# PSUM banks shared by two streams as a table names them, and the scaling of the 64-wide self-attention probabilities on GpSimd

### What is the reference?

```python
h = ln(x) * (1 + scale) + shift            # scale, shift from the conditioning
q, k, v = h @ Wq, h @ Wk, h @ Wv           # 16 heads; layer 2 rotates q and k
a = softmax(q @ k.T * head_dim ** -0.5)
x = x + (a @ v) @ Wo + bo
x = x + cross_attention(ln_mod(x), context)
x = x + feed_forward(ln_mod(x))            # glu-gelu, gelu(tanh), gelu, gelu
```

### Which lines change?

Two things change in the program, and both tables with them. The eight PSUM banks belong to nobody: `claim` takes the next digit of a table `BANKS`, in the order in which TensorE's steps are written, and the readers look the bank up by the label of the use. And the scaling of the probabilities of the 64-wide self-attention leaves VectorE's program for GpSimd's; VectorE keeps the reciprocal of the sums. The addition of the output bias on GpSimd goes behind the scaling of the first half of head pair 1 in those blocks. The `ORDER` strings of all five engines that have one are new; `sync` and the others still interleave two streams.

```diff
@@
 ORDER = dict(
-    tensor=("0001110000000001010000111110101101111000110000110110100110101001011010010110100101100010010101010000"
+    tensor=("0001110000000001001010010111010001011011101000101100101110000111100010010110101101100010111001001010"
...
+BANKS = (
+    "0123456732547742361061031063425730642041273473415260734152602571345360435207106572051431640135071231"
...
@@
+        banks = [ctx.enter_context(nc.psum_tensor(f"psum{i}", [P, 512], F32)) for i in range(8)]
+        place, reader, bank_order = {}, {}, iter(BANKS)
+
+        def bank(s, *label):
+
+            return banks[place[(s,) + label]]
...
-            b.bank = {n: ctx.enter_context(nc.psum_tensor(f"psum_{n}{s}", [P, 512], F32)) for n in ("A", "B", "T", "O")}
@@
-            def claim(name, sig, *label):
-
-                if name in reader:
-                    pe.wait_ge(*reader[name])
-                reader[name] = sig.at(*label)
-                return b.bank[name]
+            def claim(sig, *label):
+
+                i = int(next(bank_order))
+                if i in reader:
+                    pe.wait_ge(*reader[i])
+                reader[i] = sig.at(*label)
+                place[(s,) + label] = i
+                return banks[i]
@@ scores_by_rows
-                        banks = [claim("AB"[h2], b.act, k, "exp", p, h2) for h2 in range(2)]
+                        into = [claim(b.act, k, "exp", p, h2) for h2 in range(2)]
@@ turned (TensorE)
-                        T = claim("T", (b.act, b.dve)[h2], k, "pT", r, h2)
-                        pe.wait_ge(*b.dve.at(k, "norm", r, h2))
+                        T = claim((b.act, b.dve)[h2], k, "pT", r, h2)
+                        pe.wait_ge(*b.pool.at(k, "norm", r, h2))
@@ normalised (VectorE)
                         v.reciprocal(b.rs[:, c:c + 4], b.sums[:, c:c + 4]).then_inc(*b.dve.mark(k, "rsum", p))
-                        eng.wait_ge(*b.dve.at(k, "rsum", p))
-                        for h2 in range(2):
-                            for i in (2 * h2, 2 * h2 + 1):
-                                pr = b.p[:, p % 2, i * N:(i + 1) * N]
-                                last = v.tensor_scalar(pr, pr, b.rs[:, c + i:c + i + 1], None, ALU.mult)
-                            last.then_inc(*b.dve.mark(k, "norm", p, h2))
@@ gpsimd_program
+                if kind == "self" and hd == 64:
+                    for p in range(8):
+                        for h2 in range(2):
+                            yield
+                            eng.wait_ge(*b.dve.at(k, "rsum", p))
+                            for i in (2 * h2, 2 * h2 + 1):
+                                pr = b.p[:, p % 2, i * N:(i + 1) * N]
+                                last = g_.tensor_scalar(pr, pr, b.rs[:, p * 4 + i:p * 4 + i + 1], None, ALU.mult)
+                            last.then_inc(*b.pool.mark(k, "norm", p, h2))
+                            if p == 1 and h2 == 0:
+                                yield from add_bias()
+                else:
+                    yield from add_bias()
```

More of the change, by code:

```diff
@@ L109 @@
[L109 to L128, removed]
@@ L330, in _ @@
             def _(pe):
-                ps = S[0].bank["A"]
+                ps = banks[0]
                 pe.wait_ge(mods_loaded, 32)
@@ L351, in _ @@
                 m = mod_all[:, :, :].rearrange("p b j -> p j b")
-                nc.vector.tensor_tensor(m, S[0].bank["A"][:, 0:2 * NORMS * NB].rearrange("p (j b) -> p j b", b=NB),
+                nc.vector.tensor_tensor(m, banks[0][:, 0:2 * NORMS * NB].rearrange("p (j b) -> p j b", b=NB),
                                         vec("mod_bias", 0, 2 * NORMS).unsqueeze(2).broadcast_to([P, 2 * NORMS, NB]),
@@ L428, in tensor_program @@
                 yield
-                names, left, right, _ = fold_job(s, part)
+                left, right, _ = fold_job(s, part)
                 pe.wait_ge(fold_loaded, 16)
-                banks = [claim(names[u], (b.act, b.dve)[u], "fold", part, u) for u in range(2)]
+                into = [claim((b.act, b.dve)[u], "fold", part, u) for u in range(2)]
                 for c in range(4):
@@ L434, in tensor_program @@
                         rows = slice(64 * u, 64 * u + 64)
-                        last = mm(banks[u][0:CD, c * P:(c + 1) * P], left[rows, c, :], right[rows, c, :])
+                        last = mm(into[u][0:CD, c * P:(c + 1) * P], left[rows, c, :], right[rows, c, :])
                         if c == 3:
@@ L478, in tensor_program @@
                                     yield
-                                A = claim("AB"[half], b.dve, k, "k", half)
+                                A = claim(b.dve, k, "k", half)
                                 for u in range(2):
@@ L487, in tensor_program @@
                             yield
-                            B = claim("OT"[half], b.act, k, "v", half)
+                            B = claim(b.act, k, "v", half)
                             for u in range(2):
@@ L536, in project_values @@
                             yield
-                            A = claim("TO"[half] if rope else ("AT", "BO")[half][ti], b.act, k, "v", ti, half)
+                            A = claim(b.act, k, "v", ti, half)
                             mm(A[:, :], b.hT[:, ti * P:(ti + 1) * P], wv[:, half * 512:(half + 1) * 512])\
@@ L616, in scores @@
                             pe.wait_ge(*b.dve.at(k, "k_slot", x))
+                        into = [claim(b.dve, k, "max", x, ti, g) for g in range(4)]
                         for g in range(4):
-                            claim("ABTO"[g], b.dve, k, "max", x, ti, g)
-                        for g in range(4):
-                            mm(b.bank["ABTO"[g]][:, :], b.q8[quarter(g), x, ti * P:(ti + 1) * P],
+                            mm(into[g][:, :], b.q8[quarter(g), x, ti * P:(ti + 1) * P],
                                b.k8_slot[quarter(g), 2 * x:2 * x + 2, :]).then_inc(*b.pe.mark(k, "scores", x, ti, g))
@@ L635, in scores_by_keys @@
                         pe.wait_ge(*b.dve.at(k, "q_max", x))
+                        into = [claim(b.act, k, "exp", x, kt, g) for g in range(4)]
                         for g in range(4):
-                            claim("ABTO"[g], b.act, k, "exp", x, kt, g)
-                        for g in range(4):
-                            mm(b.bank["ABTO"[g]][:, :], b.k8[quarter(g), x, kt * P:(kt + 1) * P],
+                            mm(into[g][:, :], b.k8[quarter(g), x, kt * P:(kt + 1) * P],
                                b.q8_slot[quarter(g), 2 * x:2 * x + 2, :]).then_inc(*b.pe.mark(k, "scoresT", x, kt, g))
@@ L644, in values @@
                         yield
-                        A = claim("A", b.act, k, "heads", x)
+                        A = claim(b.act, k, "heads", x)
                         if x == 0:
@@ L674, in tensor_program @@
                     pe.wait_ge(*b.dve.at(k, "k"))
-                    banks = [claim("ABTO"[c], b.dve, k, "max", c) for c in range(4)]
+                    into = [claim(b.dve, k, "max", c) for c in range(4)]
                     for x in range(2):
@@ L679, in tensor_program @@
                                 rows = slice(64 * half, 64 * half + 64)
-                                last = mm(banks[2 * x + half][:, ti * N:(ti + 1) * N], b.q8[rows, x, ti * P:(ti + 1) * P],
+                                last = mm(into[2 * x + half][:, ti * N:(ti + 1) * N], b.q8[rows, x, ti * P:(ti + 1) * P],
                                           b.k8x_pair[rows, x, :, :])
@@ L692, in tensor_program @@
                     pe.wait_ge(*b.dve.at(k, "q_max"))
-                    banks = [claim("ABTO"[g], b.act, k, "exp", g) for g in range(4)]
+                    into = [claim(b.act, k, "exp", g) for g in range(4)]
                     for x in range(2):
                         for g in range(4):
-                            last = mm(banks[g][:, x * N:(x + 1) * N],
+                            last = mm(into[g][:, x * N:(x + 1) * N],
                                       b.k8x_pair[quarter(g), x, 2 * (g % 2):2 * (g % 2) + 2, :], b.q8[quarter(g), x, :])
@@ L700, in tensor_program @@
                     yield
-                    A = claim("A", b.act, k, "heads", 1)
+                    A = claim(b.act, k, "heads", 1)
                     pe.wait_ge(*b.dve.at(k, "v"))
@@ L721, in scores_by_rows @@
                                 r0 = 64 * h2
-                                last = mm(banks[h2][:, ti * N:(ti + 1) * N], b.qT[r0:r0 + 64, p, ti * P:(ti + 1) * P],
+                                last = mm(into[h2][:, ti * N:(ti + 1) * N], b.qT[r0:r0 + 64, p, ti * P:(ti + 1) * P],
                                           b.kk[r0:r0 + 64, p * N:(p + 1) * N])
@@ L788, in tensor_program @@
                                 pe.wait_ge(*b.dve.at(k, "k", 1))
-                        banks = claim("A", b.dve, k, "sub", half), claim("B", b.act, k, "exp", half, 1)
+                        into = claim(b.dve, k, "sub", half), claim(b.act, k, "exp", half, 1)
```

(70 more changed lines are left out.)

212 lines of the change are left out of this document (127 added, 85 removed).

### What does the profiler show before the change?

How to read it: one execution, slowest core, us unless ns; L and a number is a source line. 1 busy time by engine, 2 the same in 40 slices (tenths; PEclk the granted TensorE clock), 3 DMA queues, 4 the chain that set the end, 5 groups by cost and what they waited for, 6 DMA issues and landing times.

```text
span 1935.8 us, 32429 instructions
## 1 busy us (share of the span) xinstructions
PE 1596.0 (82%) x11588; PEld 1077.5 (56%) x11588; DVE 1264.0 (65%) x3151; ACT 924.6 (48%) x2735; POOL 314.9 (16%) x454
## 2 busy tenths in 40 slices
PE   6997788777899778976899977997779987789767
PEld 5675455553667445654466734665446673556535
DVE  2867578664486748766448665876644866587754
ACT  2743446343574254632457434554245643455434
POOL 1001141310101115021010111502111010241201
PEclk9998999898998999978899989997899997999888
DMA  7000010100000002010000000201000000010000
GB/s 316 1 10 1 1 69 21 56 1 1 7 1 5 1 1 92 7 50 1 1 6 5 6 1 1 88 18 39 1 1 6 1 1 0 20 69 28 28 1 7
DMA packets 23979, 46.89 MB, mean 24 GB/s; under 512 B 4624, under 2 KB 9488, under 8 KB 23056
## 3 DMA queue, kind: packets, MB, share of 16 engines
q1 hardware_dynamic: 23824, 44.83, 6.1%
HBM read 16.50 MB, written 1.05 MB: 9 GB/s over the span
## 4 chain that ended last, share of the span: by engine, by line
PE 58%; DVE 18%; ACT 14%; issue 5%; POOL 2%; DMA 2%; SPq 1%; DVEq 0%; POOLq 0%; ACTq 0%
PE psum_A L422 26%; PE psum_O L422 9%; ACT keys_probs L874 9%; PE psum_B L422 8%; PE psum_T L425 7%; PE psum_T L422 5%; DVE qT L1214 4%; PE psum_A L425 2%; ACT hT L874 2%; ACT qT L874 2%; DVE keys_probs L1284 2%; DVE negmax L1263 1%; DMA weights<-in_fold 1%; POOL rstd L1375 1%; DVE x_normed L1127 1%
## 5 line engine op out<-in xcount | busy, mean ns | idle before, releaser
L1373 POOL TENSOR_SCALAR var_eps<-mean_var 128x2 f32<-128x2 f32 x96 | 20.9, 218 | 1408.4 <-DVE mean_var L1088 1408.1
L874 ACT ACTIVATE keys_probs<-psum_B,negmax 128x64 f32<-128x64 f32 (+1 forms) x512 | 196.2, 405 | 43.9 <-DVE negmax L1303 28.4
L422 PE MATMUL psum_A<-keys_probs,qT 64*64 64x64 f32 (+1 forms) x1024 | 167.8, 336 | 55.7 <-ACT keys_probs L874 29.7
L425 PE MATMUL psum_T<-consts,keys_probs 128*128 128x128 f32 x1152 | 181.7, 287 | 15.8 <-DVE keys_probs L1320 8.4
L425 PEld LDWEIGHTS psum_T<-consts,keys_probs 128*128 128x128 f32 x1152 | 128.6, 144 | 97.2 <-issue 51.9
L422 PE MATMUL psum_B<-keys_probs,qT 64*64 64x64 f32 (+1 forms) x1024 | 169.2, 337 | 0.0
L422 PEld LDWEIGHTS psum_A<-keys_probs,qT 64*64 64x64 f32 (+1 forms) x1024 | 109.4, 184 | 102.5 <-issue 37.8
L874 ACT ACTIVATE hT<-psum_T,mod 128x256 f32<-128x256 f32 x96 | 54.1, 563 | 223.1 <-PE psum_T L425 222.8
L1284 DVE TENSOR_SCALAR keys_probs<-keys_probs,rsums 128x256 f32<-128x256 f32 x512 | 153.9, 364 | 4.5
L422 PE MATMUL psum_A<-values,qT 32*128 32x512 f32 (+1 forms) x192 | 98.3, 611 | 56.1 <-DVE qT L1214 34.9
L422 PE MATMUL psum_O<-probsT,values 128*64 128x256 f32 x1024 | 137.2, 391 | 2.9 <-ACT keys_probs L874 1.8
(11 more groups left out here) (218 smaller groups left out, 4244.4 us busy)
## 6 DMA issues: line engine op xcount, KB each, us to landing
values<-probsT SPq DMA_DIRECT2D x64, 128.0 KB, 2.0
values<-keys_probs SPq DMA_DIRECT2D x64, 128.0 KB, 2.0
keys_probs<-probsT SPq DMA_DIRECT2D x64, 128.0 KB, 2.0
weights<-in_weights SPq DMA_DIRECT2D x1, 3584.0 KB, 11.0
weights<-in_weights SPq DMA_DIRECT2D x1, 2816.0 KB, 12.9
weights<-in_fold SPq DMA_DIRECT2D x1, 2688.0 KB, 18.8
keys_probs<-keys_probs SPq DMA_DIRECT2D x16, 128.0 KB, 2.1
keys_probs<-in_mod_w SPq DMA_DIRECT2D x1, 1408.0 KB, 6.3
```

Of the source, the lines that this page charges most:

```text
L422: return nc.tensor.matmul(out, lhsT, rhs, start=start, stop=stop)
L425: return nc.tensor.transpose(out, in_, ident[0:n, 0:n])
L874: return nc.scalar.activation(out, in_, func, **kw)
L1373: g_.tensor_scalar(b.ve[:, :], b.mv[:, :, 1], EPS[la], None, ALU.add).then_inc(*b.pool.mark(k, "ve"))
```

### How long did it take before?

| | before |
|---|---|
| median of 3 runs | 1944.09 us |
| the profiled execution's own time | 1937.69 us |
| span of the profile | 1935.8 us |
| granted TensorE clock, mean | 0.937 |
| PE busy | 1596.0 us, 82% |
| DVE busy | 1264.0 us, 65% |
| ACT busy | 924.6 us, 48% |
| POOL busy | 314.9 us, 16% |

### What did the forecast say?

The prediction took TensorE to bound the kernel, busy for 1596.0 of 1935.8 us. Its sum was 1944 - 45 + 15 - 20 = 1894, said as 1900 us for what the new orders lose elsewhere, between 1848 and 1950.

### Did it help?

Change in run time: -0.69%.

| | before | after |
|---|---|---|
| median | 1936.47 us (12 runs, 1930.91 to 1944.86) | 1924.76 us (12 runs, 1917.05 to 1930.54) |
| ratio | | 0.9931, 95% interval 0.9910 to 0.9952 |
| span of the profile | 1935.8 us | 1921.9 us |
| granted TensorE clock, mean | 0.937 | 0.947 |

What follows compares the result with a forecast made beforehand.

Steps and rivals of the forecast that it cites:

- TensorE is dense in the first self-attention, other engines' answers set the pace elsewhere: First 64-wide self-attention: TensorE busy 114.11 of 120 us, little to win; in later stages other engines and banks set its pace.
- The two stretches read for the other stages: The 8-wide stage and the rotary layer's later part, where TensorE was read as busy 77.22 and 69.72 of 100 us.
- A GpSimd scaling takes 500 ns, a pair 2.0 us, so GpSimd keeps up: 64-wide self-attention: estimated 500 ns a scaling, 2.0 us a head pair, against some 3.2 us of TensorE work.
- The move off VectorE is worth 45 us and GpSimd gives back 15: Chain of waits: an eighth less VectorE work takes off some 45 us; GpSimd's longer scaling gives back some 15.
- the two terms: The 45 us taken off VectorE's share of the chain and the 15 us given back by GpSimd's longer scaling.
- Shared banks bring 20 us: TensorE's waits on the exponentials, 80.7 and 63.9 us: shared banks counted at 20 us, mostly outside the dense stage.
- The strongest way to the other side: 729 ns a scaling, near 1975 us: Self-attentions wait for probabilities: 2.9 us a pair, VectorE and GpSimd hindering each other in SBUF; chance of any slowdown 0.13.

### Why the change brought 0.7% and not 2.3%

The main cause: the change joins a large gain and a large loss that nearly cancel. The gain is the shared banks: alone, on the orders of before, they took the kernel from 1930.97 to 1866.96 us (ratio 0.9664). The loss is the scaling of the probabilities on GpSimd in the form that the change uses, four `tensor_scalar` of 932 ns for a head pair, 3.73 us, where TensorE has 3.2 us of work on a pair: with the scaling back on VectorE and all else as in the kernel after, the time is 1863.59 us against 1924.76, so that it costs 61 us. TensorE waited 89.3 us for the scalings in the kernel after, and 6.0 us when they were made two shorter multiplies. The new orders by themselves do nothing that can be told (1863.59 with them, 1866.96 without, both with shared banks and VectorE's scaling).

| who scales (orders and shared banks of the kernel after) | a head pair, us | kernel, us | ratio to before |
|---|---|---|---|
| GpSimd, four one-input scalings by the inverse sums | 3.73 | 1924.76 | 0.9931 |
| GpSimd, four by a constant (division left out) | 3.40 | 1896.08 | 0.9778 |
| GpSimd, two multiplies of 128x512 | 2.08 | 1830.17 | 0.9460 |
| VectorE, four of 377 ns | 1.51 | 1863.59 | 0.9635 |

The time fell inside the forecast range by luck, since two large errors had opposite signs: the move was forecast at 30 us gained and lost 61, the shared banks at 20 gained and gave 64. Point by point:

- *TensorE is dense in the first self-attention, other engines' answers set the pace elsewhere.* Right for the first self-attention of the kernel before: TensorE was busy for 114.11 us of 120. It was read as "little can be won"; what it also says is that anything slower than TensorE's 3.2 us a pair (about 1.0 for the scores, 1.0 for the heads and 1.2 for the turning, in the chain of waits) loses there at once, and that is where most of the loss fell: over the four turns the layer 0 self-attentions took 41.4 us more than before and the rotary ones of layer 2 13.4 more. The two stretches read for the other stages hold more than their names: in the first turn the 8-wide self-attention runs from 175 to 232 us and the rotary one from 268 to 362, so that 350 to 450 us is mostly layer 2's cross-attention and feed-forward and the start of layer 3.
- *A GpSimd scaling takes 500 ns, a pair 2.0 us, so GpSimd keeps up.* This is the step that failed. It takes 932 ns, a pair 3.73 us, and GpSimd did not keep up: in one stretch of the first self-attention fourteen scalings in a row, 12.63 us, set the time alone, and TensorE's busy time between 50 and 100 us fell from 48.59 to 40.20 us. The estimate was set between the copy (292 ns for 128 columns) and the 729 ns of the two-input addition, as if that were a ceiling; it was none.
- *The move off VectorE is worth 45 us and GpSimd gives back 15.* With the change as it is, VectorE's share of the chain of waits did not fall (18% before, 19% after) and GpSimd's rose from 2% to 23%. At the length that was assumed the net size comes out: with the scaling as two-input multiplies on GpSimd a pair takes 2.08 us, and the kernel is 33 us faster than with VectorE (1830.17 against 1863.59), where the two terms make 30. That each of the two had its size isn't shown. The four long scalings cost 95 us more than these two multiplies (1924.76 - 1830.17), and turn the gain into the loss of 61.
- *Shared banks bring 20 us.* The second miss, in the other direction: alone they bring 64 to 65 us, part of which may go with TensorE's clock (at nearly equal clocks 49 us are left). The prediction counted one kind of wait and a guessed share of it. TensorE waited on the 8-wide maxima too (56.6 us, 31.5 with shared banks), and the gain was spread: with the banks alone the layer 0 self-attentions became 10.9 us shorter, the rotary ones 10.4, the 8-wide ones 17.5, the cross-attentions 27.0. With the same free choice among only four banks for each stream the kernel took 1904.18 us, 31 less than before, and the wait on the maxima stayed at 56.9 us. The times are measured; how the gain splits between waits is only read from the traces.
- *The strongest way to the other side: 729 ns a scaling, near 1975 us.* That probabilities would come too late was the right mechanism, and the price of a scaling was still too low. Moved alone, on the orders and named banks of before, the scaling took the kernel to 2016.82 us; the change as a whole did not come near 1975, as the shared banks gave back 64. VectorE did not lengthen GpSimd's scalings (921 to 982 ns), and they did not lengthen VectorE's maxima (678 ns after, 679 to 683 before). But GpSimd does hold VectorE's own scaling up: in the kernel before, ten of the 512 began while a GpSimd addition ran and took 542 to 1410 ns, and the others 340 to 356. With the scaling back on VectorE, in the kernel with the new orders and shared banks, the mean of all was 377 ns instead of 364. VectorE is spared this where GpSimd scales.

The Trainium skill, GPSIMD Engine Reference, section Engine selection, puts two-input elementwise work on GpSimd at about twice VectorE's time and one-input work at roughly line rate. On the first half, a two-input multiply of 128x512 takes 1040 ns on GpSimd and 720 on VectorE here, 1.4 times as long. The rows go against the second half: the one-input scaling takes 932 ns on GpSimd and 364 on VectorE, 2.6 times as long, and per column it is slower than the two-input multiply (3.6 ns against 2.0).

### What carries over to other kernels?

Before work goes to an idle engine, compare its time per step with the slowest engine's time per step in that stage, by a row of that very form on that engine; an average load of 16% says nothing, and without such a row the range must hold the case that it doesn't fit. Where several tiles of one engine share eight PSUM banks, let each use take the bank that is released first, over all streams: under unchanged orders that alone gave 3.4%, half of it even with four banks for each stream. And measure such parts one by one: 3.4% gained by the banks and 3.1% lost by the scaling (0.9931 against 0.9635) looked like one small change.

### What did the runs show of the hardware?

- On GpSimd a one-input `tensor_scalar` of 128x256 float32 takes 932 ns with a factor per partition and 849 with a constant; a two-input multiply of 128x512, with the factor broadcast along the columns, takes 1040. The operation with one more operand does twice the work in 12% more time. Two-input additions of 128x512 with both operands full take 1276 ns.
- GpSimd's scaling was not stretched by VectorE's work here, which was mostly reading PSUM: minimum 921, median 930, maximum 982 ns over 512 scalings, and 1033, 1039 and 1047 over the 256 multiplies.
- The other way round it happens. VectorE's scaling, from SBUF to SBUF, took 340 to 356 ns in 502 of 512 cases in the kernel before, and 542 to 1410 ns in the ten in which a GpSimd addition had already begun: each of these ended 146 to 153 ns after that addition. In five cases VectorE's scaling had begun first, and took 340 to 355 ns. VectorE's maxima, which read PSUM, took 678 ns in the mean when a GpSimd instruction ran (229 of 256 in the kernel after) and 682 when none did. The scalings on VectorE, of the kernel before and of the kernel after with the scaling put back (minimum, median, maximum; first and last start):

```profile
L1284 DVE TENSOR_SCALAR keys_probs<-keys_probs,rsums x512: 340/348/1410, 50.0 to 1778.1; 128x256 f32<-128x256 f32 x171
```

```profile
L1311 DVE TENSOR_SCALAR keys_probs<-keys_probs,rsums x512: 339/348/1410, 53.6 to 1714.5; 128x256 f32<-128x256 f32 x171
```

- TensorE's mean granted clock does not explain the loss: it was 0.940 to 0.955 in the runs of the kernel after, 0.939 to 0.946 with the scaling back on VectorE, and 0.935 to 0.939 in the fastest kernel, with the two multiplies. With the shared banks alone it was 0.951 to 0.959 against 0.937 to 0.948 before, and may carry part of that gain.
